# Where a block's second mask, outputs, gating and residual stand among the next block's work in a pipelined state-space mixer

## The diff under test

In block b the second mask of block b-1 goes from recursion step 8 to step 11. The gating goes from recursion step 15 into the operand stage, where the residual was, and the residual goes about three products later. On PE the unmasked products `product(b, 1, 7)` and `own_values(b)` now stand ahead of `outputs_local` and the first half of `outputs_state`, and the second half of `outputs_state` stands behind the first two `scale` calls. On ACT the copies that feed that second half (`spread_states(b - 1, 4)`) stand behind `own_values`.

```diff
 first_half on PE
                 sums(b, 1, 2)
+                product(b, 1, 7)
+                own_values(b)
                 if before:
                     outputs_local(b - 1)
                     outputs_state(b - 1, 0)
-                product(b, 1, 7)
-                own_values(b)
-                if before:
-                    outputs_state(b - 1, 4)
                 sums(b, 1, 3)
                 scale(b, 0)
                 scale(b, 1)
+                if before:
+                    outputs_state(b - 1, 4)
 first_half on ACT
-                if before:
-                    spread_states(b - 1, 4)
                 rows_out(b, 1, 7, 8)
...
                 split_scales(b, 0)
                 own_values(b)
+                if before:
+                    spread_states(b - 1, 4)
                 roots(b, 1)
 block_steps on DVE
                 def after_e(gh):
                     if gh == 0 and before:
-                        residual(b - 1)
+                        gated(b - 1)
...
                 def after_t(gh):
                     if gh == 0:
                         row_scales(b, 1)
+                        if before:
+                            residual(b - 1)
...
                 if before:
-                    hooks[8] = lambda b: mask_scores(b - 1, 2)
-                    hooks[15] = lambda b: gated(b - 1)
+                    hooks[11] = lambda b: mask_scores(b - 1, 2)
```

## What the kernel has to compute

```python
value = silu(conv4(x @ W_in_value));  gate = x @ W_in_gate
Bz, Bx, Cz, Cx = rows_normalised(value @ W_bc)         # 4 x 32 heads x 32 states
# per token t, head h
S = 1 / (1 + dt*kd + dt*dt*A)
z = S * (z - dt*A*s + dt*Bz*u)
s = s + dt*z + dt*Bx*u
y = sum_n(Cz*z) + sum_n(Cx*s)
x = x + ((y + skip*value) * silu(gate)) @ W_out
x = x + ffn(layernorm(x))
```

## Where the time went without the edit

| what | value |
|---|---|
| time, median of 3 (lowest to highest) | 912.59 us (910.25 to 915.97) |
| the profiled execution: its time, its span | 911.87 us, 910.1 us |
| DVE busy | 801.2 us, 88% of the span |
| PE busy / its weight loads | 700.7 us, 77% / 539.2 us, 59% |
| ACT busy, POOL busy | 481.2 us, 53%; 439.3 us, 48% |
| recursion on DVE, L1315 and L1319, 1024 instructions | 301.4 us |
| operand products on DVE, L1357, 128x1024 | 1.21 to 1.23 us each |
| L1334, reciprocal in `row_scales`, DVE | 1.74 us each |
| L419, `d_rows`, PE, 128 matmuls (8 per call of `d_rows`) | 33.7 us |
| L493, `scale`, PE | 256 matmuls (8 in a call), 44.9 us |

### Profiler output for the unedited kernel

One profiled execution on the slowest core, in us unless ns is written; L12 is line 12 of the kernel. 1 busy time (PEld: TensorE's weight loads), 2 busy tenths in 40 slices (PEclk: granted clock), 3 DMA queues, 4 the chain that ended last, 5 costly groups with the idle time before them and its releaser, 6 DMA issues.

```text
span 910.1 us, 37561 instructions
## 1 busy us (share of the span) xinstructions
PE 700.7 (77%) x16912; PEld 539.2 (59%) x16912; DVE 801.2 (88%) x1574; ACT 481.2 (53%) x721; POOL 439.3 (48%) x578
## 2 busy tenths in 40 slices
PE   2267967977798769877798769885988789868875
PEld 2244655656566656656566557664665566647764
DVE  5667898999999999978999999999998999998411
ACT  2165665637474637455564648454835565364433
POOL 3000143594458456554459445745655545945350
PEclk9687997999899979899799989999998969968996
DMA  6022401211022102210122003210221011100000
GB/s 210 0 72 69 131 1 50 72 58 31 26 78 73 34 3 72 80 50 7 31 80 70 30 6 97 67 40 3 78 74 50 7 49 49 30 8 14 20 16 7
DMA packets 19152, 44.22 MB, mean 49 GB/s; under 512 B 3136, under 2 KB 9424, under 8 KB 18864
## 3 DMA queue, kind: packets, MB, share of 16 engines
q1 hardware_dynamic: 18992, 41.82, 14.2%
HBM read 39.13 MB, written 2.49 MB: 46 GB/s over the span
## 4 chain that ended last, share of the span: by engine, by line
DVE 47%; PE 31%; issue 9%; ACT 5%; POOL 3%; DMA 0%; DVEq 0%; POOLq 0%; ACTq 0%
PE ps L457 10%; DVE rec_t L1315 9%; DVE ZS L1319 9%; DVE ps L1357 6%; PE ps L554 5%; DVE AB L1357 5%; PE ps L473 3%; DVE E L1398 3%; POOL C L1147 3%; DVE raw L1357 2%; DVE rt L1334 2%; DVE AB L1284 2%; PE ps L637 2%; DVE AB L1276 2%; PE ps L653 2%
## 5 line engine op out<-in xcount | busy, mean ns | idle before, releaser
L457 PE MATMUL ps<-V,w_ring 128*128 128x256 f32 x1024 | 266.7, 409 | 34.9 <-ACT raw L892 18.9
L457 PEld LDWEIGHTS ps<-V,w_ring 128*128 128x128 f32 x1024 | 197.6, 202 | 79.7 <-issue 29.7
L1319 DVE TENSOR_TENSOR ZS<-ZS,rec_t 128x128 f32<-128x128 f32 x512 | 151.1, 333 | 0.0
L1315 DVE TENSOR_TENSOR rec_t<-AB,ZS 128x128 f32<-128x128 f32 x512 | 150.3, 332 | 0.3
L554 PE MATMUL ps<-C,raw 32*32 32x32 f32 x8192 | 95.4, 200 | 47.7 <-issue 34.1
L882 ACT ACTIVATE sq<-ps 128x512 f32<-128x512 f32 x128 | 76.5, 599 | 105.2 <-PE ps L457 104.4
L554 PEld LDWEIGHTS ps<-C,raw 32*32 32x32 f32 x8192 | 85.7, 112 | 70.2 <-issue 70.0
L1147 POOL TENSOR_TENSOR C<-AB,raw 128x1024 f32<-128x1024 f32 x32 | 75.6, 2389 | 80.1 <-DVE AB L1357 80.1
L1136 POOL TENSOR_TENSOR raw<-AB,E 128x1024 f32<-128x1024 f32 x16 | 38.1, 2380 | 106.7 <-DVE AB L1357 106.7
L1357 DVE TENSOR_TENSOR ps<-raw,ps 128x1024 f32<-128x1024 f32 x64 | 78.2, 1222 | 12.1 <-PE ps L493 11.3
L1184 POOL TENSOR_TENSOR st_all<-hist,kin 128x128 f32<-128x128 f32 x64 | 47.2, 738 | 75.2 <-ACT kin L941 70.8
(11 more groups left out here) (182 smaller groups left out, 1370.6 us busy)
## 6 DMA issues: line engine op xcount, KB each, us to landing
w_ring<-in_w_bc SPq DMA_DIRECT2D x64, 512.0 KB, 3.4
x_scratch<-raw SPq DMA_DIRECT2D x1, 1024.0 KB, 3.9
xt<-in_x SPq DMA_DIRECT2D x8, 128.0 KB, 2.2
out_y<-xn_pad SPq DMA_DIRECT2D x8, 128.0 KB, 3.5
x<-x_scratch SPq DMA_DIRECT2D x7, 128.0 KB, 3.5
coef<-in_sel SPq DMA_DIRECT2D x1, 512.0 KB, 5.5
w_conv<-in_conv_w SPq DMA_DIRECT2D x1, 512.0 KB, 4.6
w_ring<-in_w SPq DMA_DIRECT2D x2, 256.0 KB, 2.7
```

The lines of the kernel that those rows point to most:

```text
L457: mm = pe.matmul(ps[:, 6 + u % 2, TB * i:TB * i + TB], weights[:, half, P * g4:P * g4 + P], V[:, half, :], start=(half == 0), stop=(half = ...
L1315: dve.tensor_tensor(rec_t[:, gh], m, two_ways(ZS, *src, r), ALU.mult).then_inc(rec_m, 1)
L1319: dve.tensor_tensor(two_ways(ZS, *new, r), two_ways(ZS, *old, r), rec_t[:, gh], op).then_inc(rec_a, 1)
```

## Forecast, written ahead of the run

VectorE, busy for 88% of the span, was taken to bound the kernel. With 9 to 11 us of waits won and 4 to 6 us of new waits, net about 5 us: 912.6 - 5 = 908 us, range 901 to 916.

## Timing with the edit

New time over old: 1.0059, so slower.

The changed kernel takes 917.83 us (median of 20 runs, 914.98 to 923.23), the kernel before 912.7 us in the same comparison (20 runs, 906.99 to 918.9). The ratio is 1.0059, with a 95% interval of 1.004 to 1.0078: the change makes the kernel about 5 us slower. The profiled executions differ by about as much, a span of 914.8 us against 910.1 us, so the two traces can be set against each other. Each trace is one execution of its kernel.

What follows compares the result with a forecast made beforehand.

Steps and rivals of the forecast that it cites:

- VectorE bounds the kernel, and only its waits can be won: Whole kernel: VectorE is busy for 88% of the span; the change takes no work away, only VectorE's waits for TensorE.
- 9 to 11 us of old waits won: Six steady blocks: of 12.1 us waits ahead of second mask (7.4), gating (0.9) and residual (3.8), 9 to 11 won.
- A new wait of 0.6 to 1 us in each of six blocks, 4 to 6 us: Operand stage: chain through gating to a later scale takes 14.3 us, VectorE arrives at 13.7; loss 4 to 6 us.
- One wait per block: Operand stage: the chain was set against VectorE's path at one scale, after nine products; 0.6 to 1 us a block.
- The way to the other side: TensorE reaches projection and step rows some 2 us later, blocks wait 2.5 us or more; about 920 us, no own chance.

## Review

### Why the prediction was wrong

About 5 us were predicted as won, and 5 us were lost. The main cause of the measured outcome is the place of the gating. Four products into the operand stage it starts a chain: ScalarE's table load, gate and value, TensorE's step rows (`d_rows`), their copy, the second set of step rows, and the row scales (`scale`) that VectorE's products read. The chain brings the third and fourth row scales of the stage 15.6 us late in the six steady blocks (all but the first and the last), more than the 12.1 us of old waits that the change removes. With the gating at the start of the stage and all else as changed the kernel took 906.8 us, where the kernel before took 910.3 on the same chip: ratio 0.9974, against 1.0059 for the change, about 8 us less. With the gating and residual moved alone in the kernel before it took 924.4 us against 910.3. That kernel with the change's orders on TensorE and ScalarE added, and the mask still at its old place, took 925.3 us, so those orders cost nothing that the runs can tell.

- **VectorE bounds the kernel, and only its waits can be won.** Right: its busy time changed by 2.7 us of 801, and the difference of the spans is accounted for by its waits and that.
- **9 to 11 us of old waits won.** Right, and even a little low: all 12.1 us ahead of mask, gating and residual vanished from the trace (0.3 of the 0.9 us ahead of the gating lay in the last block and not, as the prediction has it, in the six steady ones). With only the mask put back the kernel became 10 us slower, with 6.8 us of waits ahead of the mask. A small part was given back, as the recursion steps that now fill the wait run beside GpSimd: 2.7 us, of which 2.0 us went again with the mask put back. The prediction had no term for that. The Trainium skill, GPSIMD Engine Reference, Specifications, says that GpSimd's interfaces to SBUF are shared with VectorE and contend with instructions that have two SBUF inputs. The trace agrees: two such instructions of the recursion, with both inputs in SBUF, take up to 0.97 us beside GpSimd and 0.48 us alone.
- **A new wait of 0.6 to 1 us in each of six blocks, 4 to 6 us.** This is the step that failed. The chain from the gating to the fourth scale was the right one, but its cost was 15.6 / 6 = 2.6 us a block. Two terms were missing from it. The first is the table load of 1.28 us. It stands behind the wait for the gating in ScalarE's order; in the kernel before it cost nothing, because the gating had ended before ScalarE came to it and the next value was waiting for TensorE. With the load put ahead of that wait the kernel took 904.6 us, ratio 0.9943 to the kernel before against 1.0059, about 10.5 us less; slow step rows in one block instead of three are part of that. The second is TensorE's clock: in three of six blocks the granted clock over the step rows was 0.50 to 0.56, and they took 3.50 to 3.75 us instead of 1.97, behind idle times such as 0.77 and 1.90 us. Where the clock held at 1.00, the chain can be checked: from the start of the stage at 711.37 to the product behind the fourth scale at 726.63 it took 15.3 us, against 14.3 predicted, and VectorE would have been there in 13.5 us, against 13.7 predicted. The difference is 1.8 us, not 0.6, and the load of 1.28 us accounts for most of the gap: without it 0.5 us is left. As an estimate from these waits, 1.8 x 6 = 10.8 of the 15.6 us are the chain at full clock, 7.7 of them the load, and 4.8 us are the low clock.
- **One wait per block was counted; there were two places.** The prediction compared the chain with VectorE's own path at the fourth scale alone, which is enough while the third comes in time. With slow step rows the third was late too, by 1.7 to 2.3 us.
- **The way to the other side.** About 920 us was named for the case that TensorE comes 2 us later to the projection and the step rows, because the second half of the outputs stands behind the first scales. The time was near by luck, as that is not what happened: TensorE was early. It waited for the gating in four of the six blocks (0.77 to 1.89 us) and for ScalarE in all six (0.27 to 1.91 us). With the gating at the start of the stage VectorE did wait for those outputs, 0 to 1.6 us in a steady block.

The load's own length could have been read in the kernel before, where it stands in each steady block with 1.28 us. The Trainium skill, ScalarE: Activation LUTs, What ACT_TABLE_LOAD costs, gives about 1283 ns for the load and about 1380 ns more for a drain. The trace agrees on the load (1283 ns, the mean of seven) but not on the drain, and the measurement decides: with ScalarE idle ahead of the load, it took 1.4 us from the end of the gating to the start of the gate with the load in it.

### What to carry to other kernels

When work that another engine waits for is moved later, follow the whole chain behind it to its last reader, and write down every instruction that stands behind the wait on that engine, table loads too, also those that cost nothing today. Where a chain makes TensorE wait, price it a second time with its matmuls at the lower granted clock: here the step rows took 1.97 us at one level and up to 3.75 us at the other. And part a move of several things into its pieces: here the later mask was worth about 10 us, while the new places of gating and residual cost about 15 us when they were moved alone, and a few lines each took them apart.

### What the runs showed of the hardware

Behind idle times of TensorE below 2 us its step rows ran at a low granted clock in some blocks, 0.53 in the one shown above. In the changed kernel three of six first sets of step rows took 3.50 to 3.75 us, with idle times of 0.77 to 1.89 us ahead of the projection and 1.41 to 1.90 us ahead of the step rows; with the mask back at step 8, and with gating and residual moved alone, five of six took 2.49 to 3.75 us and one took 1.97 us. With the table load out of the chain, and 0.63 us of idle time ahead of most of them, one of six was slow (3.42 us); with the gating at the start of the stage, and no idle time ahead of them, none was. Blocks with nearly the same idle times fell on either side: in the changed kernel 0.77 and 1.90 us were followed by step rows of 3.65 us, 0.86 and 1.91 us by step rows of 1.97 us. What sets them apart stays open; no kernel here changed TensorE's idle time alone, and each trace is one execution.
